# Gathers taken tile by tile on GpSimd, and the first pair's matmuls in another order

### What is the reference?

```python
h = jnp.einsum('mh,eoh->emo', t, w1) + b1[:, None, :]
a = jnp.minimum(h[..., ::2], LIMIT)
b = jnp.clip(h[..., 1::2], -LIMIT, LIMIT)
act = a * jax.nn.sigmoid(ALPHA * a) * (b + 1.0)
y = jnp.einsum('emi,edi->emd', act, w2) + b2[:, None, :]
delta = jnp.einsum('me,emd->md', G, y)      # G: softmax gates of the four chosen experts, else 0
return x + delta.reshape(B, S, H)
```

### Which lines change?

GpSimd gathers the first unit's tiles by addresses read from the table `idx` itself, without the copy `src0`. In the loop it no longer waits once for all turned tiles, copies four columns of addresses and issues the gathers: for each tile it waits for that tile's transposes, copies that tile's two address columns, and issues that gather. On TensorE, the first product of pair 0 (`h` = 0) waits for the high parts alone, does all its passes over `xTh` (with `W1h`, then with `W1l`), then waits for the low parts and does the passes over `xTl`. The other products keep their order.

```diff
@@ -30,6 +32,7 @@
 N2 = 2
 WIDTHS = (8, 9, 10, 12, 14, 16)
 LESS = (0, 0, 2, 3)
+HIGHS_FIRST = ((0, 0), (0, 1), (1, 0))
 EPS = 1e-5
 LIMIT = 7.0
 ALPHA = 1.702
@@ -129,7 +132,6 @@
         Ri = sb("Ri", [128, E], I32)
         b1s = sb("b1s", [128, E, 3, 4])
         bcur = sb("bcur", [128, 3, 4])
-        src0 = sb("src0", [128, 4, 2])
         srcI = sb("srcI", [128, 4, 2])
         dgI = sb("dgI", [128, 4, 2])
         idx = sb("idx", [128, (E + 1) * TE + 3, 2])
@@ -535,7 +537,8 @@
                         e.wait_ge(d_g[j], come)
                         turn_x(j, free)
 
-                ready = e.snap(e.snap(turned, min_val=4, max_val=NTILES + 24) + 1)
+                high = e.snap(turned, min_val=4, max_val=NTILES + 24)
+                ready = e.snap(high + 1)
                 for i in range(4):
                     made, read = e.snap(x_ * N1 + (i + 1)), e.snap(u * 4 + (i + 1))
                     e.wait_ge(e_lo1, made)
@@ -545,11 +548,13 @@
 
                     def part(w):
                         if i == 0:
-                            e.wait_ge(e_xl, ready)
+                            e.wait_ge(e_xh, high)
                         for h, P_, q in ((0, PA, e_l1a), (1, PB, e_l1b)):
                             t = 0
-                            for k in range(4):
-                                for xl, wl in PASSES:
+                            for ks, passes in (((0, 1, 2, 3), PASSES),) if i + h else tuple(((0, 1, 2, 3), (o,)) for o in HIGHS_FIRST):
+                                if passes == ((1, 0),):
+                                    e.wait_ge(e_xl, ready)
+                                for k, (xl, wl) in itertools.product(ks, passes):
                                     m = e.matmul(P_[i % 2][:, 0:32 * w], (W1h, W1l)[wl][:, i, 2 * k + h, :],
                                                  (xTh, xTl)[xl][:, bass.ds(par, 1), k, 0:32 * w], start=(t == 0), stop=(t == 11))
                                     t += 1
@@ -1202,16 +1207,15 @@
                 e.wait_ge(d_rows[i], 16 * (B // 2))
             e.wait_ge(d_zrow, 16)
             e.wait_ge(a_base, 2 * B)
-            e.tensor_copy(src0[:], idx[:, 0:4, :]).then_inc(e_src, 1)
-            e.wait_ge(e_src, 1)
             for j in range(4):
-                e.indirect_dma_start(ys[j][:], None, rows, bass.IndirectOffsetOnAxis(src0[:, j, 0:1].bitcast(I32), axis=0)).then_inc(d_first[j], 16)
+                e.indirect_dma_start(ys[j][:], None, rows, bass.IndirectOffsetOnAxis(idx[:, j, 0:1].bitcast(I32), axis=0)).then_inc(d_first[j], 16)
             e.wait_ge(v_te, 3)
             e.wait_ge(d_idx, 16)
             n = units(e)
             was, now, nxt, fut = many_regs(e, "pool_was", 3), many_regs(e, "pool_now", 3), many_regs(e, "pool_nxt", 3), many_regs(e, "pool_fut", 3)
-            given, added = e.alloc_register("pool_given"), e.alloc_register("pool_added")
-            e.reg_mov(given, 4)
+            turned, placed, added = e.alloc_register("pool_turned"), e.alloc_register("pool_placed"), e.alloc_register("pool_added")
+            e.reg_mov(turned, 4)
+            e.reg_mov(placed, 1)
             e.reg_mov(added, 0)
             e.reg_mov(was[0], 0)
             e.reg_mov(was[2], 0)
@@ -1229,10 +1233,9 @@
                 more = count(regs)
                 for j in range(4):
                     with e.If(more > LESS[j]):
-                        e.reg_add(given, given, 1)
                         gather(j)
 
-            place(row(nxt), 2)
+            place(row(nxt), 1)
             gathers(nxt)
             e.wait_ge(d_zero, 16)
             e.wait_ge(d_base, 16 * B)
@@ -1257,10 +1260,18 @@
             with e.Fori(0, n) as u:
                 take(e.snap(u + 1))
                 add_back()
-                e.wait_ge(e_tx, e.snap(given, min_val=4, max_val=NTILES + 24))
-                e.sem_inc(e_go, 1)
-                place(row(fut), e.snap(u + 3))
-                gathers(fut)
+                near, far = count(nxt), count(fut)
+                for j in range(4):
+                    with e.If(near > LESS[j]):
+                        e.reg_add(turned, turned, 1)
+                    with e.If(far > LESS[j]):
+                        e.reg_add(placed, placed, 1)
+                        e.wait_ge(e_tx, e.snap(turned, min_val=4, max_val=NTILES + 24))
+                        e.sem_inc(e_go, 1)
+                        e.tensor_copy(srcI[:, j:j + 1, :], idx[:, bass.ds(e.snap(row(fut) + j), 1), :]).then_inc(e_src, 1)
+                        e.wait_ge(e_src, e.snap(placed, min_val=1, max_val=NTILES + 24))
+                        e.sem_inc(e_go, 1)
+                        gather(j)
                 for regs, came in ((was, now), (now, nxt), (nxt, fut)):
                     for a, q in zip(regs, came):
                         e.reg_mov(a, q)
```

More of the change, by code:

```diff
@@ L1 @@
+import itertools
 import numpy as np
```

### What did one profiled run look like?

The page is one execution under the profiler, slowest core; times in us unless marked ns, Lnnn a source line. Parts: engine busy times, 40 slices in busy tenths (PEclk is TensorE's granted clock), DMA queues, the critical chain, the costliest instruction groups (busy, mean ns, idle before and its releaser), DMA issues.

```text
span 817.2 us, 16543 instructions
## 1 busy us (share of the span) xinstructions
PE 764.0 (93%) x4067; PEld 652.0 (80%) x4068; DVE 462.9 (57%) x927; ACT 417.6 (51%) x691; POOL 303.7 (37%) x287
## 2 busy tenths in 40 slices
PE   8999996289999999999998999999999999999993
PEld 3666664178989889988887888898999888898892
DVE  3899886337556554556457554646446373735531
ACT  4577563045556444655456555536445454645531
POOL 0157767622331423431522433324333243335212
PEclk9999997599999999999999999999999999999997
DMA  8757743234857755655847754647535464654323
GB/s 289 221 189 230 249 143 97 64 103 138 179 127 219 161 120 142 122 154 160 193 103 218 194 120 108 160 125 179 129 46 154 121 162 134 166 128 77 39 26 39
DMA packets 107768, 117.02 MB, mean 143 GB/s; under 512 B 11808, under 2 KB 77344, under 8 KB 107744
## 3 DMA queue, kind: packets, MB, share of 16 engines
q1 hardware_dynamic: 88896, 77.32, 30.8%
q0 software_dynamic: 18848, 39.40, 25.0%
HBM read 88.06 MB, written 28.94 MB: 143 GB/s over the span
## 4 chain that ended last, share of the span: by engine, by line
PE 85%; issue 4%; DVE 3%; DMA 3%; POOL 3%; ACT 1%; POOLq 0%; DVEq 0%; ACTq 0%
PE ps L553 41%; PE ps L500 24%; PE ps L408 7%; PE ps L396 5%; PE ps L479 4%; POOL tab L1178 2%; DMA xg<-rows,srcI 1%; PE ps L425 1%; PE ps L391 1%; DVE W1l L1113 1%; PE ps L416 1%; PE ps L586 1%; ACT hTh L771 0%; DMA ys<-rows,src 0%; DVE hv L1104 0%
## 5 line engine op out<-in xcount | busy, mean ns | idle before, releaser
L553 PE MATMUL ps<-xTh,W1h 128*128 x768 | 258.0, 336 | 12.6 <-issue 6.9
L553 PE MATMUL ps<-xTh,W1l 128*128 x768 | 250.5, 326 | 0.0
L553 PE MATMUL ps<-xTl,W1h 128*128 x768 | 250.4, 326 | 0.0
L1255 POOL DMA_INDIRECT out<-ys,dgI x75 | 118.4, 1579 | 307.6 <-ACT ys L729 288.5
L553 PEld LDWEIGHTS ps<-xTh,W1h 128*128 128x128 f32 x768 | 144.8, 188 | 22.8 <-issue 18.2
L553 PEld LDWEIGHTS ps<-xTh,W1l 128*128 128x128 f32 x768 | 144.7, 188 | 5.1
L553 PEld LDWEIGHTS ps<-xTl,W1h 128*128 128x128 f32 x768 | 144.9, 189 | 4.6
L729 ACT ACTIVATE ys<-ps,dgI 128x512 f32<-128x512 f32 x75 | 51.6, 689 | 137.4 <-DVE ps L1075 137.4
L500 PE MATMUL ps<-W2h,hTh 128*128 x288 | 112.4, 390 | 0.2 <-DVE hTl L1108 0.2
L500 PE MATMUL ps<-W2l,hTh 128*128 x288 | 112.4, 390 | 0.0
L500 PE MATMUL ps<-W2h,hTl 128*128 x288 | 112.3, 390 | 0.0
(11 more groups left out here) (153 smaller groups left out, 974.3 us busy)
## 6 DMA issues: line engine op xcount, KB each, us to landing
W1f<-in_wts SPq DMA_DIRECT2D x64, 512.0 KB, 4.8
W2f<-in_wts SPq DMA_DIRECT2D x32, 512.0 KB, 6.3
X<-in_x SPq DMA_DIRECT2D x8, 512.0 KB, 6.7
Kt<-in_ctx SPq DMA_DIRECT2D x8, 512.0 KB, 4.6
Vt<-in_ctxT SPq DMA_DIRECT2D x8, 512.0 KB, 4.0
rows<-tt SPq DMA_DIRECT2D x8, 512.0 KB, 3.0
out<-base SPq DMA_DIRECT2D x8, 512.0 KB, 2.9
b2s<-in_bias SPq DMA_DIRECT2D x16, 256.0 KB, 7.9
```

What stands on the lines that cost most here:

```text
L553: m = e.matmul(P_[i % 2][:, 0:32 * w], (W1h, W1l)[wl][:, i, 2 * k + h, :], (xTh, xTl)[xl][:, bass.ds(par, 1), k, 0:32 * w], start=(t == 0) ...
L1255: e.indirect_dma_start(out, bass.IndirectOffsetOnAxis(dgI[:, j, 0:1].bitcast(I32), axis=0), ys[j][:], None, compute_op=ALU.add).then_inc(d ...
```

### What were the times without the change?

| | before |
|---|---|
| median time | 818.15 us (817.89 to 819.5) |
| profiled execution, its time | 819.1 us |
| profiled execution, its span | 817.2 us |
| TensorE matmul busy | 764.0 us (93%) |
| VectorE busy | 462.9 us (57%) |
| ScalarE busy | 417.6 us (51%) |
| GpSimd busy | 303.7 us (37%) |
| address copies `srcI<-idx`, number | 25 |
| gathers `xg<-rows`, number | 71 |
| share of TensorE on the chain that ended last | 85% |

### Faster or slower?

The edit hardly moved the run time (-0.34%).

The changed kernel took 815.85 us (median of 7 runs, 815.07 to 816.75), the kernel before 818.28 us in the same series (median of 7, 817.89 to 819.5): 2.4 us less, a ratio of 0.9966 with a 95% interval of 0.9957 to 0.9976.

A forecast was written before the change was run, and what follows sets the result against it. TensorE was taken to bound the kernel, so only its idle time could be won: 0.46 + 0.3 + 0.5 = 1.3 us, and 818.15 - 1.3 = 816.9 us. The range was 815.3 to 818.7 us.

The forecast's parts named there:

- The sum of 1.3 us: Whole forecast gain: 0.46 us and 0.3 us at the entry, 0.5 us from the gathers tile by tile.
- 0.76 us counted at the entry: Two entry terms together: 0.46 us for gathering directly from the table, 0.3 us for the first matmul's wait.
- The entry, 0.46 us for the dropped address copy: Path from routing table to first transposes: dropping the 0.20 us copy and 0.26 us before the first gather removes 0.46 us.
- The first matmul at the entry, 0.3 us for not waiting for the low part: First matmul came 1.10 us after the last low part; high-part matmuls releasable about 0.7 us sooner, 0.3 us counted.
- The doubt that the prediction itself named: At the entry, idle matmuls ended only at 168.61 us, so most of the 1.10 us may be TensorE's own fetching.
- In later units TensorE waits for no low part at all, so the new order brings nothing there.: Units after the first: no low part is waited for, so high parts first was counted as no gain.
- The gathers, 0.5 of 1.8 us: Gathers start up to three pairs earlier; TensorE waits 1.8 us for tiles, longest wait blamed on a slow copy; 0.5 us counted.
- The way to the other side, more slow copies (71 instead of 25): Per-tile copies as slow as 1.78 us delay gathers and add-backs, take VectorE's time; about 820.0 us; slower by over 0.2%: 0.12.

The follow-up runs named there:

- control: Kernel before, with only TensorE, ScalarE and VectorE taking a unit's fields over by a maximum with zero instead of a move; 818.42 us, ratio 0.9996.

### Why was the prediction right or wrong?

The forecast was 816.9 us with 815.3 to 818.7 as the range; 815.85 us was measured, inside the range. The outcome held most likely, a change within 0.2% (0.51), did not come: the kernel is 0.34% faster, for which the chance was 0.37. The sum of 1.3 us was short of the 2.4 us measured, and its terms were wrong one by one. That the time still lies in the range is in part luck: 0.76 us counted at the entry gave nothing that can be measured, the gathers gave more than twice their 0.5 us, and the starts of later units, put at nothing, gave about 1.1 us.

**Main cause of the measured outcome.** Two parts of the change took idle time of TensorE away, by the medians about half each. The first is the gathers. With GpSimd's loop alone changed, the kernel took 817.24 us against 818.42 us for its control, 1.2 us less: tile 0's gather near 436 us no longer waits for tile 3's transposes, goes out 3.7 us sooner, and the idle time of TensorE behind it is gone. In the seven traced kernels that keep the single wait it was 1.58, 0.97, 1.81, 1.19, 1.85, 0.64 and 1.40 us, in the three that wait tile by tile nothing. The second is TensorE's first matmul of each unit, which now waits for the count of high parts in the place of the count of low parts. With TensorE's part alone changed, the kernel took 817.30 us, 1.1 us less. Over the fourteen waits ahead of first-layer matmuls that all ten traces list between 430 and 790 us, TensorE stood for 8.7 to 9.2 us in the seven kernels that wait for the low parts there, and for 7.7 us in the three that wait for the high parts. The two parts alone add up to 2.3 us of the 2.4 us, closer than the noise would let one expect: against the kernel before in the same series, the interval of the one reaches from 0.5 to 2.0 us, that of the other from 0.9 to 2.4 us.

**The entry, 0.46 us for the dropped address copy.** Wrong in its size and in its result. The prediction took off the copy (0.20 us) and the 0.26 us that passed before the first gather. The copy and a piece of 0.06 us before it went, but 0.26 us still pass before the first gather without the copy: from the landing of the routing table to that gather it took 0.52 us before and 0.26 us after. Of that, too, nothing reached the first product, which started at 169.75 us after 169.77 us. TensorE's own idle matmuls ended 0.24 us sooner, and the stretch between them and the first product grew from 1.16 to 1.39 us. In ten traces this stretch took 0.62 to 1.39 us; what sets it is open. The step that failed was to read rows of the chain as time that the end gets back, when a second path, through TensorE's own work, was almost as long. This part was not run alone: in the nine traces that keep the copy the first product starts anywhere from 169.48 to 170.05 us, so a gain of 0.26 us would not show in single traces.

**The first matmul at the entry, 0.3 us for not waiting for the low part.** The doubt that the prediction itself named, that the time behind the idle matmuls may be TensorE's own, was right, the 0.3 us was not: nothing came that the two traces show.

**"In later units TensorE waits for no low part at all, so the new order brings nothing there."** The first half is right: the trace of the kernel before names no low part as what TensorE waited for there. The conclusion is the step that failed on this side. The gap at each start of a unit where TensorE stands idle became about 0.1 us shorter. A kernel with the old order of passes, but with the wait for the high parts ahead of the first matmul, had the short gaps too (0.13 us behind `W1l` in the place of 0.25 us); one with the new passes and the old wait had the long ones (0.24 us). So which of two counts, both reached long before, TensorE waited for ahead of its first matmul made a difference of 0.1 us, though the profile names neither as a cause of waiting. Why is open.

**The gathers, 0.5 of 1.8 us.** TensorE waited twice for gathered tiles, 1.58 us at 442 us and 0.22 us at 662 us, and the prediction gave the one the other's cause. It called the longest wait one that the transposes did not hold, and gave the copy of 1.78 us at 653 us for its cause. That copy belongs to the short wait. The long one comes from a copy at 434.89 us, which had stood for 4.42 us until the transposes of tile 3: exactly what the separate waits take away. The mechanism was on the page, and the term should have been the whole of that wait, about 1.4 us as the mean of the seven traces above ((1.58 + 0.97 + 1.81 + 1.19 + 1.85 + 0.64 + 1.40) / 7 = 1.35).

**The way to the other side, more slow copies (71 instead of 25) that would hold up later gathers and take VectorE's time.** The slow copies came (68 copies in all): GpSimd's busy time rose by 18.4 us, and a copy of a quarter of the size still took up to 1.82 us. They cost nothing that shows in the changed kernel: TensorE waited for no gathered tile, and VectorE's busy time is the same (463.0 after 462.9 us). A kernel with separate waits but the old copies of all four tiles gained no more than GpSimd's loop as a whole (0.85 against 1.2 us), so the extra copies took no measurable time. One slow copy does stand in a gather's way in the kernel with the loop alone: a copy of 1.77 us at 651 us lies ahead of the gather for which TensorE waited 0.65 us at 660.68 us, much as in the kernel before.

### What carries over to other kernels?

When one engine refills several buffers in turn, let it wait for each buffer just ahead of its refill: a single wait for the last one delays the first, which is needed first. To price it, find for each idle stretch of the bottleneck engine its own chain back to the instruction that was late, since the chain of another wait can look alike and have another cause. Don't take a wait between the last real release and the first instruction of the bottleneck engine for free because its count was reached long before: which count it was made 0.1 us here, at every start of a unit where TensorE stood idle. No run left such a wait out, so what leaving it out would give isn't shown. Before a piece of a chain is counted as won, ask whether it goes with the change, and hold it against the second-longest path.

### What did the runs show of the hardware that was not expected?

The slow copies of addresses on GpSimd ended together with a subtraction on VectorE beside them. The timelines of the kernel after, GpSimd's copy of 2 elements per partition and VectorE's instructions in that time:

```profile
429.94 1.81 POOL L1271 COPY srcI<-idx 128x2 f32 x1
430.03 0.56 DVE L1113 TENSOR_TENSOR hTl<-hv,hTh 128x384 fp32r<-128x384 f32 x1 [0.40 <-ACT hTh L776]
430.50 1.22 DVE L1118 TENSOR_TENSOR W1l<-W1f,W1h 128x1024 fp32r<-128x1024 f32 x1
```

The copy ended at 429.94 + 1.81 = 431.75 us, the subtraction of `W1l` at 430.50 + 1.22 = 431.72 us. In the kernel before, the copy of 8 elements per partition at 653.23 us ended at 655.00 us, the same subtraction at 654.97 us; a copy of 8 elements with no VectorE instruction beside it, at 164.47 us, took 0.19 us. In the kernel after, all thirteen copies of 1.28 us or more ended 0.01 to 0.03 us behind a subtraction of `W1l`. So their length followed VectorE's instruction and not their own size. The Trainium skill, GPSIMD Engine Reference, section Specifications, says that GpSimd's interfaces to the on-chip memory are shared with VectorE, with contention where a VectorE instruction has two inputs there. The trace agrees with it for these copies, as the subtraction of `W1l` reads two such tensors (`W1f`, `W1h`). It is not the whole account of slow copies: in the kernel before, the one at 788.57 us took 0.76 us with no VectorE instruction in that time, and what held it is open.

And two waits that were both satisfied were not equal: from the end of `W1l` to the first matmul it took 0.17 to 0.26 us with VectorE's count of low parts waited for in between, and 0.11 to 0.15 us with ScalarE's count of high parts, at three places in each of ten traces.
